# One decoder layer (level embedding, selective scan, top-2 experts) on one core: three PSUM banks for the scan's input products, one for the C product

### What is the reference?

```
h = level_emb[levels(x)] * 0.15                      # 32 x 128 tokens, 32 levels, width 256
u = layernorm(h)
x_ssm, z = split(u @ w_in.T + b_in);  z = silu(z)
dt = softplus(x_ssm @ w_dt.T + b_dt)
B = x_ssm @ w_B.T + b_B;  C = x_ssm @ w_C.T + b_C    # state size 16
for t in sequence:                                   # selective scan, 256 channels x 16 states
    s = exp(A * dt[t]) * s + dt[t] * B[t] * x_ssm[t]
    y[t] = sum over states of s * C[t]
h = h + layernorm(((y + D * x_ssm) * z) @ w_out.T + b_out + u) * gamma + beta
x = layernorm(h)
probs = softmax(x @ router_w.T);  top 2 of 8 experts, capacity 1280 each
h = h + sum over the 2 experts of gate * (gelu(x @ w1[e]) @ w2[e])
```

### Which lines change?

The input products rotate over three banks in place of two, and from the second chunk on PE issues B two steps ahead and behind A and C. The C product keeps one bank in place of two, so A and C of a step wait until ACT has copied the C product of the step before. The sums start at step 5 of a chunk in place of 4. The projection, gates, normalisations and routing are moved on by two half steps (one step); the entries of `between`, which place the early expert tiles, stay where they are.

```diff
--- before.py
+++ after.py
@@ -338,7 +338,7 @@
         bank = [ps(f"bank{k}", [P, CHUNK]) for k in range(4)]
         zbank = bank[0]
         misc = ps("misc", [P, CHUNK])
-        abank, cbank, bbank = bank[0], bank[1:3], [bank[3], misc]
+        abank, cbank, bbank = bank[0], bank[1], [bank[3], misc, bank[2]]
         ybank = ps("ybank", [P, CHUNK])
         pre = ps("pre", [P, TILES * HID])
 
@@ -410,9 +410,9 @@
 
         STEPS = (NCHUNK + 3) * PG
         NG = NCHUNK * PG
-        T_SUM = 4
-        L_STEP, N_STEP = 39, 43
-        AFTER_A = (("C", 0, 0), ("Z", 9, 0), ("Z", 15, 1), ("T", 37, 0), ("T", 38, 1))
+        T_SUM = 5
+        L_STEP, N_STEP = 40, 44
+        AFTER_A = (("C", 0, 0), ("Z", 9, 0), ("Z", 15, 1), ("T", 38, 0), ("T", 39, 1))
         AFTER_B = (("L", L_STEP, 0), ("N", N_STEP, 0))
 
         def after_decay(n):
@@ -426,11 +426,14 @@
                     if (n - at) % PG == 0 and 0 <= (n - at) // PG < NCHUNK]
 
         A_ORDER = [item for n in range(STEPS) for item in ([("A", n, 0)] if n < NG else []) + after_decay(n)]
-        B_ORDER = [("B", 0, 0)] + [item for n in range(STEPS)
-                                   for item in ([("B", n + 1, 0)] if n + 1 < NG else []) + after_input(n)]
+        def inputs_at(n):
+
+            return range(min(n + (1 if n < PG else 2), NG), min(n + 1 + (1 if n + 1 < PG else 2), NG))
+
+        B_ORDER = [("B", 0, 0)] + [item for n in range(STEPS) for item in [("B", k, 0) for k in inputs_at(n)] + after_input(n)]
         a_at = {item: k for k, item in enumerate(A_ORDER)}
         b_at = {item: k for k, item in enumerate(B_ORDER)}
-        b_bank = [k % 2 if k <= b_at["B", NG - 1, 0] else 0 for k in range(len(B_ORDER))]
+        b_bank = [k % 3 if k <= b_at["B", NG - 1, 0] else 0 for k in range(len(B_ORDER))]
 
         def same_bank_before(at):
             return next((B_ORDER[k] for k in range(at - 1, -1, -1) if b_bank[k] == b_bank[at]), None)
@@ -443,11 +446,11 @@
             c, g = divmod(n, PG)
             return len(group_list) * c + sum(1 for k in group_list if k < g)
 
-        S_GATE, S_STATS1, S_GAMMA, S_H = (23, 7), (12, 13, 14, 15), 16, 23
-        S_STATS2, S_NORM2, S_LOW = 25, 32, 43
-        S_CHOOSE, S_PLACE = 2 * (L_STEP - PG) + 3, 2 * (N_STEP - PG) + 3
-        A_STD1, A_STD2, A_NORM2, A_HIGH = 20, 31, 37, 40
-        T_PROJECT, T_BASE = (9, 10, 11, 12), 20
+        S_GATE, S_STATS1, S_GAMMA, S_H = (25, 9), (14, 15, 16, 17), 18, 25
+        S_STATS2, S_NORM2, S_LOW = 27, 34, 45
+        S_CHOOSE, S_PLACE = 50, 58
+        A_STD1, A_STD2, A_NORM2, A_HIGH = 22, 33, 39, 42
+        T_PROJECT, T_BASE = (11, 12, 13, 14), 23
 
         PER_CHUNK = 5
 
@@ -874,7 +877,7 @@
                         act.wait_ge(even_v, evens(VEC_EVEN, before) + 1)
                     else:
                         act.wait_ge(even_p, evens(POOL_EVEN, before) + 1)
-                A(caslot(n_), cbank[n_ % 2][:, :], ACT.Copy).then_inc(ca_copied, 1)
+                A(caslot(n_), cbank[:, :], ACT.Copy).then_inc(ca_copied, 1)
 
             def copy_c(c):
 
@@ -1567,7 +1570,7 @@
                     if main:
                         if q % 2 == 1 and q // 2 in VEC_EVEN:
                             mul_even(c, q // 2)
-                        if q == S_GATE[0]:
+                        if q == (S_GATE[0] if c else 23):
                             gate_z(c, 0)
                         if not prev:
                             table_op(q)
@@ -1641,7 +1644,7 @@
 
                 n_ = PG * c + g
                 wait(pe, a_copied, a_at["A", n_, 0])
-                wait(pe, ca_copied, n_ - 1)
+                wait(pe, ca_copied, n_)
                 if g == 0 and c < 2:
                     pe.wait_ge(onehot_ready, 4 * (c + 1))
                 if c == 0 and g % QG == 0:
@@ -1651,7 +1654,7 @@
                     cols = slice((2 * g + j) * P, (2 * g + j + 1) * P)
                     half = slice(j * PAIRS, (j + 1) * PAIRS)
                     a_last = mm(abank[:, half], ac_table[UP, cols], two_marks[:, pairs_of(c)], start=True, stop=True)
-                    c_last = mm(cbank[n_ % 2][:, half], ac_table[LOW, cols], split_marks[:, 0, pairs_of(c)], start=True, stop=True)
+                    c_last = mm(cbank[:, half], ac_table[LOW, cols], split_marks[:, 0, pairs_of(c)], start=True, stop=True)
                     if j == 1:
                         a_last.then_inc(a_ready, 1)
                         c_last.then_inc(ca_ready, 1)
@@ -1861,17 +1864,20 @@
                     if odd:
                         continue
                     n_ = PG * c + g
-                    sums = main and g >= T_SUM and g % 2 == 0
+                    t_sum = T_SUM if c else 4
+                    sums = main and g >= t_sum and (g - t_sum) % 2 == 0
                     if n_ == 0:
                         expand_ac(0, 0)
                         expand_c(0)
                         expand_ac(0, 1)
                         expand_b(0, 0)
                     if sums and c == 0:
-                        sum_states(c, (g - T_SUM) // 2)
-                    if n_ + 1 < NG:
-                        expand_b(*divmod(n_ + 1, PG))
-                    if n_ + 2 < NG:
+                        sum_states(c, (g - t_sum) // 2)
+                    if c > 0 and n_ + 2 < NG:
+                        expand_ac(*divmod(n_ + 2, PG))
+                    for k in inputs_at(n_):
+                        expand_b(*divmod(k, PG))
+                    if c == 0:
                         expand_ac(*divmod(n_ + 2, PG))
                     for kind, cp, k in after_decay(n_ + 2):
                         if kind == "C":
@@ -1886,9 +1892,10 @@
                         else:
                             count_pairs(cp)
                     if sums and c > 0:
-                        sum_states(c, (g - T_SUM) // 2)
-                    if prev and g < T_SUM and g % 2 == 0:
-                        sum_states(c - 1, (g + PG - T_SUM) // 2)
+                        sum_states(c, (g - t_sum) // 2)
+                    t_before = T_SUM if c > 1 else 4
+                    if prev and g < t_before and (g - t_before) % 2 == 0:
+                        sum_states(c - 1, (g + PG - t_before) // 2)
 
             chunks(body)
             pe.wait_ge(tiles_ready, 1)
```

### What did one profiled run look like?

How to read it: one execution, slowest core, us unless ns; L and a number is a source line. 1 busy time by engine, 2 the same in 40 slices (tenths; PEclk the granted TensorE clock), 3 DMA queues, 4 the chain that set the end, 5 groups by cost and what they waited for, 6 DMA issues and landing times.

```text
span 917.6 us, 17820 instructions
## 1 busy us (share of the span) xinstructions
PE 702.3 (77%) x5348; PEld 453.6 (49%) x5349; DVE 589.1 (64%) x1148; ACT 472.0 (51%) x791; POOL 498.2 (54%) x426
## 2 busy tenths in 40 slices
PE   3143668785876768676785778799999999999992
PEld 1011123231322324123241556688888888888882
DVE  5998789878697886978879273665543333333330
ACT  3243346645546554565634827367755555555550
POOL 3377678855978879688796406342222333222222
PEclk9995569686877868778777898989999999999997
DMA  6999801201121121211201223355533333332222
GB/s 209 279 269 272 216 12 33 60 12 47 41 68 50 36 68 56 64 43 34 65 24 43 66 70 79 86 149 141 152 61 48 48 49 52 48 51 47 47 23 23
DMA packets 63984, 74.30 MB, mean 81 GB/s; under 512 B 5895, under 2 KB 57646, under 8 KB 63664
## 3 DMA queue, kind: packets, MB, share of 16 engines
q1 hardware_dynamic: 51632, 57.90, 22.8%
q0 software_dynamic: 12288, 15.58, 10.2%
HBM read 31.44 MB, written 43.52 MB: 82 GB/s over the span
## 4 chain that ended last, share of the span: by engine, by line
PE 59%; DVE 21%; ACT 8%; issue 8%; DMA 1%; SPq 1%; POOL 0%; POOLq 0%; ACTq 0%; DVEq 0%
PE bank L1792 6%; PE ybank L1711 6%; PE bank L1794 6%; PE bank L1793 6%; DVE weights L1224 5%; PE pre L1724 4%; PE pre L1817 3%; PE pre L1818 3%; PE pre L1816 3%; PE ybank L1816 3%; PE ybank L1817 3%; PE ybank L1818 3%; PE bank L1653 2%; ACT arena L866 2%; PE bank L1692 2%
## 5 line engine op out<-in xcount | busy, mean ns | idle before, releaser
L764 POOL DMA_INDIRECT out<-arena x64 | 102.8, 1606 | 227.5 <-DVE arena L1523 205.7
L742 POOL TENSOR_TENSOR weights<-weights,arena 128x512 f32<-128x512 f32 x128 | 181.9, 1422 | 44.3 <-DVE weights L1230 28.7
L1792 PE MATMUL bank<-arena,weights 128*128 128x256 f16 x512 | 142.4, 278 | 15.4 <-issue 7.3
L937 ACT ACTIVATE arena<-bank 128x512 f32<-128x512 f32 x128 | 76.4, 597 | 133.5 <-PE bank L1794 129.2
L1504 DVE SCALAR_TENSOR_TENSOR arena<-arena 128x512 f16<-128x512 f32 x128 | 87.5, 691 | 85.7 <-ACT arena L941 85.5
L1793 PE MATMUL bank<-arena,weights 128*128 128x256 f16 x512 | 141.9, 277 | 0.0
L1794 PE MATMUL bank<-arena,weights 128*128 128x256 f16 x512 | 141.5, 276 | 0.0
L866 ACT ACTIVATE arena<-bank 128x504 f32<-128x504 f32 x100 | 59.3, 593 | 106.4 <-PE bank L1653 103.5
L1224 DVE TENSOR_TENSOR_SCAN weights<-arena,bank 128x512 f32<-128x512 f32 x58 | 70.2, 1210 | 57.2 <-issue 32.5
L1653 PE MATMUL bank<-arena 64*128 64x256 f16 x256 | 59.9, 322 | 54.6 <-ACT arena L866 15.7
L718 POOL TENSOR_TENSOR weights<-weights,arena 128x504 f32<-128x504 f32 x55 | 71.7, 1304 | 53.1 <-DVE weights L1224 51.3
(11 more groups left out here) (284 smaller groups left out, 1595.9 us busy)
## 6 DMA issues: line engine op xcount, KB each, us to landing
dispatch_rows<-weights SPq DMA_DIRECT2D x18, 1192.5 KB, 18.2
arena<-in_w SPq DMA_DIRECT2D x64, 256.0 KB, 4.0
arena<-dispatch_rows SPq DMA_DIRECT2D x33, 265.0 KB, 2.9
out<-rows SPq DMA_DIRECT2D x8, 512.0 KB, 3.2
weights<-in_a_log SPq DMA_DIRECT2D x1, 2048.0 KB, 11.2
weights<-level_scratch SPq DMA_DIRECT2D x1, 1024.0 KB, 5.9
out<-arena POOLq DMA_INDIRECT x64, 3.8
weights<-in_w_inT SPq DMA_DIRECT2D x2, 256.0 KB, 3.1
```

What stands on the lines that cost most here:

```text
L742: g.tensor_tensor(pair, pair, c_sb[c % 2].unsqueeze(1).to_broadcast([P, 2, PAIRS]), ALU.mult).then_inc(odd_p, 1)
L764: g.indirect_dma_start(out=out, out_offset=bass.IndirectOffsetOnAxis(tok_i[s][:, k:k + 1], 0), in_=y_sb[s][:, k, :], in_offset=None, compu ...
L1792: mm(o, wh, x_T[s][:, 0, c, :], start=(c == 0), stop=False)
```

### How long did it take before?

| what | before |
|---|---|
| median of 3 runs | 920.84 us |
| profiled execution | 919.34 us, span 917.6 us |
| PE, DVE, ACT, POOL busy over the span | 77%, 64%, 51%, 54% |
| scans of all chunks, from the first to the last | 46.6 to 502.8 us |
| busy in the 50 us from 400 us on: PE, DVE, ACT, POOL | 34.89, 41.91, 26.32, 41.22 us |
| the same in the 50 us from 650 us on | 50.00, 22.01, 29.84, 12.98 us |
| mean granted PE clock in these two stretches | 0.81 and 1.00 of full speed |

### What did the forecast say?

In the scan stage no engine was taken as always busy: DVE and PE take turns at being late. 920.8 - 30 + 7 + 5 = 903 us, rounded to 906 us, between 891 and 921 us.

### Did it help?

The kernel now needs 5.3% more time.

The changed kernel takes 968.77 us (median of 4 runs, 963.3 to 971.18) against 920.38 us before: a ratio of 1.0531, 95% interval 1.0491 to 1.057. It is 48 us slower. The profiled execution has a span of 966.9 us at a mean granted PE clock of 0.795 (before 917.6 us at 0.861).

What follows compares the result with a forecast made beforehand.

Steps and rivals of the forecast that it cites:

- The single C bank: Scan stage: A and C wait for ACT's copy, behind a table load or normalisation; costs 1 us a chunk, 7 us.
- The gain from the third input bank: Scan stage: next scan's input already in its bank when PE runs into sums or projections; saves some 30 of 53 us.
- The tail: Behind the scans: last chunk's transposition and logits fall behind early expert tiles' products; later tiles start some 5 us later.
- The way to the other side: Scan stage: POOL and single C bank bind PE to ACT, 34 us; with late router 926 us; slower by over 0.5%: 0.15.

### Why was the prediction wrong?

The prediction was 906 us, faster, and the time came out at 968.77 us, slower by 48 us. The main cause is the move of the sums, gates, projections, normalisations and routing by a step. Made alone, it cost 34 us (953.75 against 919.61 us), about half behind the scans and half among them. The single C bank cost 25 us alone (944.67 us), and the third input bank with the input product issued two steps ahead gave back only 14 us (930.91 us with both changes of banks and the old steps). 34 + 25 - 14 = 45 us of the 48 us measured. Below, "scan stage" is the stretch from the first scan to the last and "tail" what comes behind it.

**The gain from the third input bank, put at 30 us: mis-sized, 14 us.** The prediction had the next scan's input already in its bank when PE runs into sums or projections. In the runs it was not. In the changed kernel two projections ran from 322.18 us on, and the next scan's A product (325.41 us) and its input product (325.85 us) came behind them; its exponential ended at 326.44 us and the scan started at 327.05 us. So it was at each of the seven bursts. Before the change the exponential of a scan held up by a burst had ended 7 to 8 us ahead of it; after the change DVE comes to the burst with that lead used up, and A and the input product behind it stand behind the same projections. The prediction counted only the input product as late and let A keep the lead that it had.

So the waits moved. With all of the change DVE idled 10.5 us ahead of scans in place of 59.2 us, but its waits in all did not fall (69.0 against 59.2 us): 37.1 us stand at the statistics, which need the projections, and 18.3 us at the reading of the logits. With only the banks changed the waits ahead of scans fell by 53 us against the single C bank alone, and DVE's waits in all by 12 us; the kernel gained 13.8 us. These instructions did not hold up scans by much. Of the 58 us that DVE waited at other instructions than scans in the changed kernel, some 12 passed with the exponential and the input product of the next scan ready; with only the banks changed it was some 15 of 49 us. The Trainium skill, page "PSUM — Partial Sum Buffer", section "Engine vs sequencer instructions", says that the queues of ScalarE, VectorE and GpSimd are strictly first in, first out and that matmuls keep program order. The trace agrees at the logits: DVE idled 3.05 us ahead of reading them at 333.94 us, though the next scan, later in its program, had its exponential at 332.28 us and its input product at 332.22 us.

**The single C bank, put at 1 us a chunk for seven chunks: mis-sized, 25 us.** Of its 24.4 us in the scan stage the seven later chunks made 12.7 us in place of 7, and nearly half, 11.7 us, lies in the first chunk alone. The prediction counted seven chunks; the third input bank starts with the second chunk, but the single C bank is there from the first. In that chunk ACT also builds tables, and the copy of the C product stands behind that work. The changed kernel's timeline shows one such chain: a table operation of ACT (line 828) waits 5.79 us for DVE, the copy (line 880) is behind it, and PE's next A and C products (line 1656) wait for the copy.

```profile
106.64 1.06 ACT L828 ACTIVATE weights<-weights 128x1024 f16<-128x1024 f32 x1 [5.79 <-DVE weights L1106]
107.60 0.58 ACT L880 ACTIVATE arena<-bank 128x512 f32<-128x512 f32 x1
...
108.32 0.37 PE L1656 MATMUL bank<-arena 64*128 64x256 f16 x1 [5.28 <-ACT arena L880]
...
112.95 1.93 PE L1714 MATMUL ybank<-weights,sel 128*32 128x512 f32 x8
...
115.05 1.22 DVE L1227 TENSOR_TENSOR_SCAN weights<-arena,misc 128x512 f32<-128x512 f32 x1 [4.36 <-PE ybank L1714]
```

The sums (line 1714) stand behind these products on PE, and the scan (line 1227), whose results have only four slots in the first chunk, waits for a sum: a loop through DVE, ACT and PE. With the old steps and the new banks, two C banks in the first chunk alone took that chunk from 92.5 back to 80.8 us and the kernel from 930.91 to 916.49 us, 0.6% under the kernel before (920.41 us, timed beside it).

**The tail, put at 5 us: mis-sized and placed at the wrong wait; 19 us.** That the moved steps fall behind the early expert tiles came true. But the prediction priced one product between the last chunk's transposition and its logits. What stalls PE for 20.55 us is the last chunk's second normalisation falling behind a tile that hangs on the last but one chunk's routing. Its factors are now behind a DVE instruction that waits 14.54 us for the output of the first expert tile. That output is behind eight sends on POOL, and these wait for the routing of the last but one chunk. ACT's normalisation waits for the factors, the gelu is behind it, and PE waits for the gelu. Before, the factors stood one half step ahead of that instruction. With the steps moved alone PE stalled there too, for 20.58 us. With the early tiles moved on by two half steps as well the tail fell from 434.1 to 417.6 us and the kernel to 951.36 us. Putting back the routing, but not the factors, left a stall of 15.41 us and brought nothing overall (973.3 us). The prediction also took 1.59 us for PE's wait ahead of the later tiles; that is a piece of the chain of waits, and PE itself stood idle there for 6.67 us before the change and 3.45 us after it.

**The moved steps' effect on the scan stage: not in the sum at all; 17 us.** With the steps moved alone the stage grew from 456.3 to 473.7 us, and with the steps put back under the new banks it fell from 484.7 to 467.7 us. The prediction gave the moved steps no term there and no reason for leaving it out. What moves keeps most of its own distances, but not those to the scans, tables and multiplications that stay. And not all of it moves by two half steps, as the section on the change has it: DVE's choosing and placing (`S_CHOOSE`, `S_PLACE`) move by one, a product of PE (`T_BASE`) by three. One trace of it is that PE waits 14.8 us (steps moved alone) or 19.8 us (all of the change) for the bank of the routing's counts, against 1.8 us before. Another is that DVE is busy longer with the same work: with the steps moved alone 323.1 in place of 315.2 us from the second chunk on, and under the new banks 321.8 in place of 310.1 us. Part of that are instructions that now run beside a multiplication of POOL: a small one of the routing took 1.10 us in place of 0.18 us in each of six chunks. Which of these crossings makes up the 17 us stays open: putting back the routing half did not shorten the stage (491.5 us), and no run moved the sums or the projections alone.

**The way to the other side was named, at 926 us:** the C bank binding PE to ACT and the late routing. Both happened; the price of 0.3 us for each of 112 steps left out the first chunk, and the steps' move among the scans was missing. The sum is also off: 34 us for the C bank and 5 us for the tail, less the gain of 30 us, make 930 us.

### What carries over to other kernels?

A scan, like any instruction with several inputs, waits for the last of them: before a wait for one input is subtracted, look up how much lead the others have, and what is left of it once the engine runs sooner. Here the wait went to other instructions that needed the same late engine, so an engine's total idle time tells more than the waits of one line. A buffer that is taken away must be costed where its ring is shortest and its reader busiest, here in the first chunk. When a software pipeline is moved by a step, everything interleaved with it must move too, or each crossing of a long wait with a short link of the chain must be priced; here the tail lost 19 us and the scan stage 17 us.

### What did the runs show of the hardware?

The four fp32 projections behind the last scans took 8.6 us (558.2 to 566.8 us) in the changed kernel and 4.8 us (528.2 to 533.1 us) before. The windows view (busy us and count of PE, PEld, DVE, ACT, POOL, then the granted PE clock), first of the changed kernel and then of the kernel before, has the clock at 0.61 and 1.00 there, that is in part at 1.2 GHz and wholly at 2.4 GHz. In the stretches just before, PE of the changed kernel had twice idled for about 2 us at the transpositions, but before the change it had idled for 3 us too, so the idle time alone does not tell the two apart:

```profile
555.00:568.00 13.00, 11.16 (x38) 7.01 (x37) 2.94 (x6) 4.09 (x6) 0.00 (x0) 0.61 0.00 0
```

```profile
526.00:535.00 9.00, 7.26 (x40) 5.25 (x41) 3.50 (x11) 3.57 (x5) 0.00 (x0) 1.00 0.00 0
```

The Trainium skill, page "TensorE: Matmul & The Clock Gate", section "Part 1: The HAM clock gate (the "warmup" mystery)", says that the throttled state is the default and that activity releases it. The runs do not bear out that more stalls went with a lower clock over a whole stage: from the second chunk on, the kernel with only the banks changed took 375.2 us at 0.74 and the kernel before 375.5 us at 0.79, with the same 1708 matmuls. Nor does the mean clock order the times: it was 0.795 to 0.846 in the four runs of the changed kernel, and the run at 0.846 was the longest (971.18 us); in the runs of the kernel before it was 0.825 to 0.863.

A small DVE instruction on 128 x 32 elements took 0.18 us by itself and 1.10 us when it started 0.02 to 0.04 us behind a POOL multiplication of 1.08 us; so it was in six chunks with the steps moved alone and in six with all of the change.

Three different kernels (all of the change, one C bank alone, moved steps alone) had sixth and seventh chunks of 58.0 us each, to within 0.1 us, where the kernel before had 57.2 and 55.4 us. No run here explains the common number.
